# Folding the scale of the last feed-forward product into its weights, joining the last projection to it, shortening two chunks and splitting the last store

**Profiler page.** How to read it: one execution, slowest core, us unless ns; L and a number is a source line. 1 busy time by engine, 2 the same in 40 slices (tenths; PEclk the granted TensorE clock), 3 DMA queues, 4 the chain that set the end, 5 groups by cost and what they waited for, 6 DMA issues and landing times.

```text
span 636.0 us, 11391 instructions
## 1 busy us (share of the span) xinstructions
PE 587.0 (92%) x4063; PEld 346.6 (54%) x4063; DVE 384.4 (60%) x1044; ACT 455.0 (72%) x608; POOL 142.9 (22%) x172
## 2 busy tenths in 40 slices
PE   4669999999999999999897899799989999999997
PEld 3324334444343334333334487378768888887886
DVE  7885855546444353475416764777576576675854
ACT  2368997999989999888666365556757575666672
POOL 2043222020110021103600745102013131323131
PEclk9779999999999999999989999999999999999999
DMA  7112002013422220300317220200000000000000
GB/s 225 30 34 68 2 2 68 0 40 109 162 101 101 85 83 1 102 34 14 103 26 222 66 76 38 76 2 0 1 0 2 2 18 0 2 18 1 18 2 16
DMA packets 31159, 31.00 MB, mean 49 GB/s; under 512 B 6896, under 2 KB 21008, under 8 KB 31104
## 3 DMA queue, kind: packets, MB, share of 16 engines
q1 hardware_dynamic: 29856, 27.71, 14.0%
q0 software_dynamic: 1248, 2.57, 1.1%
HBM read 13.44 MB, written 12.89 MB: 41 GB/s over the span
## 4 chain that ended last, share of the span: by engine, by line
PE 63%; DVE 19%; ACT 6%; issue 6%; POOL 2%; DMA 2%; SPq 2%; DVEq 0%; POOLq 0%; ACTq 0%
PE ps L1319 18%; PE ps L1300 8%; PE ps L92 5%; PE ps L94 4%; PE ps L93 4%; PE ps L1626 2%; PE ps L1396 2%; PE ps L1383 2%; PE ps L1212 1%; DVE r L2469 1%; DVE r L2401 1%; PE ps L1496 1%; DVE r L2398 1%; SPq L713 1%; PE ps L1388 1%
## 5 line engine op out<-in xcount | busy, mean ns | idle before, releaser
L959 ACT ACTIVATE r<-ps 128x1024 f32<-128x1024 f32 x272 | 258.3, 1034 | 36.3 <-PE ps L1300 32.7
L1319 PE MATMUL ps<-r 128*32 128x512 f32 (+3 forms) x1280 | 148.7, 551 | 2.2 <-DVE r L2041 0.9
L839 POOL TENSOR_SCALAR_AFFINE_SELECT r<-r 128x512 f32<-128x512 f32 (+1 forms) x80 | 46.9, 589 | 221.4 <-ACT r L959 221.3
L1300 PE MATMUL ps<-r2r 32*128 32x512 f32 (+3 forms) x640 | 79.2, 453 | 8.6 <-DMA r2r<-r2r 4.5
L1300 PEld LDWEIGHTS ps<-r2r 32*128 32x128 f32 x640 | 34.5, 184 | 51.2 <-issue 22.7
L877 POOL TENSOR_TENSOR r<-r 128x512 f32<-128x512 f32 x16 | 23.4, 1462 | 134.8 <-ACT r L1137 134.8
L1319 PEld LDWEIGHTS ps<-r 128*32 128x32 f32 x1280 | 27.9, 109 | 42.8 <-issue 30.4
L94 PE MATMUL ps<-r2r 128*128 128x512 f32 x112 | 44.2, 395 | 0.0
L93 PE MATMUL ps<-r2r 128*128 128x512 f32 (+1 forms) x96 | 35.8, 373 | 0.0
L817 POOL DMA_INDIRECT rows_by_expert<-r x16 | 17.7, 1109 | 63.5 <-DVE r L1956 59.6
L1137 ACT ACTIVATE r<-r 128x512 f32<-128x512 f32 x16 | 10.1, 632 | 30.3 <-DVE r L2469 30.3
(11 more groups left out here) (408 smaller groups left out, 1240.2 us busy)
## 6 DMA issues: line engine op xcount, KB each, us to landing
rows_by_expert<-r SPq DMA_DIRECT2D x34, 258.0 KB, 2.5
r2r<-r2r SPq DMA_DIRECT2D x60, 64.0 KB, 2.0
r<-in_f_W SPq DMA_DIRECT2D x1, 2048.0 KB, 9.4
r<-rows_by_expert SPq DMA_DIRECT2D x23, 64.5 KB, 1.9
res<-in_x SPq DMA_DIRECT2D x4, 256.0 KB, 4.5
r<-in_g_h1T SPq DMA_DIRECT2D x1, 1024.0 KB, 5.6
r<-in_g_h2T SPq DMA_DIRECT2D x1, 1024.0 KB, 7.8
r<-rows_by_token SPq DMA_DIRECT2D x4, 256.0 KB, 3.9
```

The costliest lines, as they stand in the source:

```text
L839: pool.affine_select(blk, blk, pattern, ALU.is_ge, nothing, base=0, channel_multiplier=-1).then_inc(s_msk, 1)
L959: act.activation(probs[:, n % PBUFS, :, :], ps[:, b:b + 2, :], ACT.Exp).then_inc(s_exp, 1)
L1300: m = pe.matmul(ps[:, 2 * (n % SBUFS) + h, at:at + TB - query], kst[32 * j:32 * j + 32, group, P * kt:P * kt + P], qst[32 * j:32 * j + 32, ...
L1319: m = pe.matmul(ps[32 * j:32 * j + 32, 6, query:TB], vp[:, kt, group, :], probs[:, (2 * v + j // 2) % PBUFS, j % 2, at:at + TB - query], s ...
```

**Old kernel.**

| what | before |
|---|---|
| time, median of 3 runs (range) | 635.24 us (633.25 to 636.52) |
| profiled execution: its own time, its span | 637.8 us, 636.0 us |
| busy: TensorE, VectorE, ScalarE, GpSimd | 92%, 60%, 72%, 22% |
| granted TensorE clock, share of full speed | 0.978 |
| chain that ended last: TensorE, VectorE, ScalarE | 63%, 19%, 6% |
| last stores `out<-res`, 256 KB each, issue to landing | 2.3 us |
| transfers `r2r<-r2r`, 64 KB each, issue to landing | 2.0 us |
| DMA issue of the last store on SyncE's queue, start | 633.32 us |

**Computes.**

```python
# state-space part, per token t
h = h * dA_t[:, :, None, None] + dtx_t[..., None] * B_t[:, :, None, :]    # h0 = 0
y_t = einsum('bhpn,bhn->bhp', h, C_t)
...
y = (y + D * x) * silu(z);  out = y @ out_proj_w.T
# feed-forward part
_tlin = lambda x, w, s: einsum('bsi,oi->bso', x, w) * s
h = silu(_tlin(x, w1_w, w1_s)) * _tlin(x, w2_w, w2_s)
h = gelu(_tlin(h, h1_w, h1_s));  h = gelu(_tlin(h, h2_w, h2_s))
return _tlin(h, w3_w, w3_s)          # the down product; w3_s has one value per output column
```

**Patch.** The scale `w3s_bc` is multiplied once into the weights `f3`, and `down_added` becomes one addition of the bank to `res`. In the last block the fourth tile's down product goes to bank 3, and the last chunk's projection is accumulated onto it there; VectorE adds the first three tiles, then the fourth, and two stores follow. The first chunk leaves out the products with the zero state, the last one the state update that nobody reads.

```diff
--- before.py
+++ after.py
@@ -294,7 +294,6 @@
         fa = r2[:, 6660:8708].rearrange("p (k t) -> p k t", k=FO)
         fb = r2[:, 8708:10756].rearrange("p (k t) -> p k t", k=FO)
         fth = r2[:, 10756:11780].rearrange("p (b t) -> p b t", b=2)
-        fst = r2[:, 11780:12292].rearrange("p (i d) -> p i d", i=TPB)
         PAD = KW - 1
         xsTh, xsTl = r2r[:, 6660:6660 + PAD + T], r2r[:, 8711:8711 + PAD + T]
         xs = r2[:, 10762:11786].rearrange("p (i d) -> p i d", i=2 * TPB)
@@ -790,9 +789,12 @@
 
             for b in range(NB):
                 sp.wait_ge(s_fin, b + 1)
-                sp.dma_start(out[TB * b:TB * b + TB, :].rearrange("(i p) d -> p i d", p=P),
-                             res[:, TPB * b:TPB * b + TPB, :]).then_inc(s_out, 16)
-            sp.wait_ge(s_out, 16 * NB)
+                n = TPB if b < NB - 1 else TPB - 1
+                sp.dma_start(out[TB * b:TB * b + P * n, :].rearrange("(i p) d -> p i d", p=P),
+                             res[:, TPB * b:TPB * b + n, :]).then_inc(s_out, 16)
+            sp.wait_ge(s_fin, NB + 1)
+            sp.dma_start(out[T - P:T, :], res[:, NT - 1, :]).then_inc(s_out, 16)
+            sp.wait_ge(s_out, 16 * (NB + 1))
 
 
         @block.gpsimd
@@ -876,6 +878,9 @@
                 pool.wait_ge(s_cx, 2 * i + 1)
                 pool.tensor_tensor(mm[:, b], ed[:, b], along(gm[:, b, :], NH), ALU.mult).then_inc(s_cm, 1)
                 pool.wait_ge(s_ce, 2 * i + 2)
+                if not i:
+                    pool.sem_inc(s_cm, 1)
+                    continue
                 pool.tensor_tensor(cs[:, b], ec[:, b], along(CT[:, P * i:P * i + P], NH), ALU.mult
                                    ).then_inc(s_cm, 1)
 
@@ -1622,9 +1627,19 @@
                 bank_free(("DOWN", b, 0))
                 pe.wait_ge(s_fg3, FO * (b + 1))
                 for i in range(TPB):
+                    joined = TPB * b + i == NCH - 1
+                    dst = ps[:, 3, 0:D] if joined else ps[:, ffn_bank("DOWN", b, 0), P * i:P * i + P]
+                    if joined:
+                        pe.wait_ge(s_ca, NCH - 1)
                     for k in range(FO):
-                        m = pe.matmul(ps[:, ffn_bank("DOWN", b, 0), P * i:P * i + P], fc[k][:, P * i:P * i + P],
-                                      f3[:, k, :], start=(k == 0), stop=(k == FO - 1))
+                        m = pe.matmul(dst, fc[k][:, P * i:P * i + P], f3[:, k, :], start=(k == 0),
+                                      stop=(k == FO - 1 and not joined))
+                    if TPB * b + i == NCH - 2:
+                        m.then_inc(s_f4, 1)
+                if b == NB - 1:
+                    pe.wait_ge(s_cg, NCH)
+                    for m_ in range(MI):
+                        m = pe.matmul(dst, yg[:, (NCH - 1) % 2, m_, :], owT[:, m_, :], start=False, stop=(m_ == MI - 1))
                 m.then_inc(s_f4, 1)
 
             def chunk(i):
@@ -1647,11 +1662,13 @@
                 pe.wait_ge(s_ch, i + 1)
                 for h in range(NH):
                     dst = ps[PD * (h % 2):PD * (h % 2) + PD, 2, P * (h // 2):P * (h // 2) + P]
-                    pe.matmul(dst, dtx[:, b, h, :], mm[:, b, h, :], start=True, stop=False)
-                    m = pe.matmul(dst, hst[:, h, :], cs[:, b, h, :], start=False, stop=True)
+                    m = pe.matmul(dst, dtx[:, b, h, :], mm[:, b, h, :], start=True, stop=(i == 0))
+                    if i:
+                        m = pe.matmul(dst, hst[:, h, :], cs[:, b, h, :], start=False, stop=True)
                 m.then_inc(s_cy, 1)
-                pe.matmul(ps[:, 2, DI:2 * DI], btd[:, i, 0:P], dtw[:, b].rearrange("p h d -> p (h d)"),
-                          start=True, stop=True).then_inc(s_cst, 1)
+                if i < NCH - 1:
+                    pe.matmul(ps[:, 2, DI:2 * DI], btd[:, i, 0:P], dtw[:, b].rearrange("p h d -> p (h d)"),
+                              start=True, stop=True).then_inc(s_cst, 1)
 
             def projected(i):
                 pe.wait_ge(s_cg, i + 1)
@@ -1694,7 +1711,6 @@
                     if o < FO - 1:
                         chunk_units(SLOT(b, FO + o))
                 down(b)
-            projected(NCH - 1)
 
 
         @block.vector
@@ -2280,6 +2296,7 @@
                 step.mark(dve.tensor_reduce(row_sums, ident.rearrange("p (q h) -> p q h", h=NH), X_AXIS, ALU.add))
                 step.mark(dve.tensor_reduce(head_row, ident.rearrange("p (q h) -> p h q", h=NH), X_AXIS, ALU.add))
                 step.mark(dve.tensor_scalar(owT, owT, 0.5, None, ALU.mult))
+                step.mark(dve.tensor_tensor(f3, f3, along(w3s_bc, FO), ALU.mult))
                 step.mark(dve.tensor_scalar(d2, d2, 0.5, None, ALU.mult))
                 step.mark(dve.tensor_scalar(hconvb, convb, 0.5, None, ALU.mult))
                 step.mark(dve.tensor_scalar(w1sh, w1s, 0.5, None, ALU.mult))
@@ -2475,22 +2492,29 @@
             def weighted(i):
                 b = i % 2
                 step.settle()
+                if i == NCH - 1:
+                    dve.sem_inc(s_cx, 1)
+                    return
                 dve.wait_ge(s_ce, 2 * i + 1)
                 dve.tensor_tensor(dtw[:, b], dtx[:, b], over(ed[:, b, :, P - 1], PD), ALU.mult).then_inc(s_cx, 1)
 
             def state_carried(i):
                 b = i % 2
-                dve.wait_ge(s_cst, i + 1)
-                dve.wait_ge(s_ce, 2 * i + 2)
-                step.mark(dve.tensor_tensor(hst, hst, over(ec[:, b, :, P - 1], PD), ALU.mult))
+                if i < NCH - 1:
+                    dve.wait_ge(s_cst, i + 1)
+                    dve.wait_ge(s_ce, 2 * i + 2)
+                    step.mark(dve.tensor_tensor(hst, hst, over(ec[:, b, :, P - 1], PD), ALU.mult))
+                else:
+                    dve.wait_ge(s_cy, NCH)
                 if i >= 2:
                     dve.wait_ge(s_co, i - 1)
                 for m_ in range(MI):
                     step.mark(dve.scalar_tensor_tensor(yg[:, b, m_, :], xc[:, m_, P * i:P * i + P], d2[:, m_:m_ + 1],
                                                        ps[:, 2, P * m_:P * m_ + P], ALU.mult, ALU.add))
                 step.settle()
-                dve.tensor_tensor(hst, hst, ps[:, 2, DI:2 * DI].rearrange("p (h d) -> p h d", h=NH), ALU.add
-                                  ).then_inc(s_ch, 1)
+                if i < NCH - 1:
+                    dve.tensor_tensor(hst, hst, ps[:, 2, DI:2 * DI].rearrange("p (h d) -> p h d", h=NH), ALU.add
+                                      ).then_inc(s_ch, 1)
                 dve.tensor_tensor(yg[:, b], yg[:, b], z2[:, :, P * i:P * i + P], ALU.mult).then_inc(s_cg, 1)
 
             def chunk_added(i):
@@ -2499,12 +2523,12 @@
 
             def down_added(b):
                 dve.wait_ge(s_f4, b + 1)
-                dve.tensor_tensor(fst, ps[:, ffn_bank("DOWN", b, 0), :].rearrange("p (i d) -> p i d", i=TPB),
-                                  along(w3s_bc, TPB), ALU.mult).then_inc(s_fr, 1)
+                dve.wait_ge(s_ca, TPB * b + TPB - 1)
+                n = TPB if b < NB - 1 else TPB - 1
+                blk = res[:, TPB * b:TPB * b + n, :]
+                dve.tensor_tensor(blk, blk, ps[:, ffn_bank("DOWN", b, 0), 0:D * n].rearrange("p (i d) -> p i d", i=n),
+                                  ALU.add).then_inc(s_fr, 1)
                 dve.wait_ge(s_fr, b + 1)
-                dve.wait_ge(s_ca, TPB * b + TPB - 1)
-                blk = res[:, TPB * b:TPB * b + TPB, :]
-                step.alone(dve.tensor_tensor(blk, blk, fst, ALU.add))
 
             def finished(b):
                 dve.wait_ge(s_ca, TPB * (b + 1))
@@ -2543,8 +2567,10 @@
                         up_gated(b + 1, o - FO)
             state_carried(NCH - 1)
             down_added(NB - 1)
-            chunk_added(NCH - 1)
-            finished(NB - 1)
+            dve.sem_inc(s_fin, 1)
+            dve.wait_ge(s_f4, NB + 1)
+            dve.tensor_tensor(res[:, NT - 1, :], res[:, NT - 1, :], ps[:, 3, 0:D],
+                              ALU.add).then_inc(s_fin, 1)
 
 
 # ---- launch: one core. The host lays the arrays out (transposes, columns, column order) ----
```

**Outcome.** Run time stayed within half a per cent, down by 0.43%.

| what | before | after |
|---|---|---|
| time, median of 19 runs each (range) | 636.86 us (633.25 to 640.69) | 633.34 us (631.65 to 636.89) |
| ratio, 95% interval | 1 | 0.9957 (0.9938 to 0.9976) |
| profiled execution: its own time, its span | 637.8, 636.0 us | 633.61, 631.8 us |
| busy: TensorE, VectorE, ScalarE, GpSimd | 92%, 60%, 72%, 22% | 92%, 60%, 72%, 23% |
| granted TensorE clock, share of full speed | 0.978 | 0.981 |

A forecast was written before the change was run, and what follows sets the result against it. The prediction took one chain at the kernel's end as the bound: TensorE's last products, VectorE's operations, one store. Gains of 1.4 and 0.3 us, less a 0.2 us charge, gave 633.7 us, range 631.7 to 635.8.

The forecast's parts named there:

- The end of VectorE: Kernel's tail: three VectorE operations behind the projection shrink to one 0.29 us add, ending near 631.85 instead of 633.24, 1.4 us.
- the predicted 0.4: Last chunk: without its 0.63 us state product, down begins near 627.1 instead of 627.51, limited by the last Gelu.
- The store: Kernel's end: the last store carries 64 KB in place of 256 KB, 2.0 against 2.3 us, saving 0.3 us.
- The charge of 0.2 us for the weight multiply: Expert stage: one VectorE multiply of the 128x512 weights, about 0.7 us, slack likely, so 0.2 us charged.
- The first chunk and the three earlier blocks: First chunk's dropped work brings nothing, its chain running through ScalarE and VectorE; three earlier scalings are hidden behind TensorE.
- The strongest way to the other side: Weight multiply fully exposed, two stores queuing, shifted instructions costing a microsecond at each block's engine handovers: 637.5 us.
- The sum: Whole kernel: the tail's gains of 1.4 us at VectorE's end and 0.3 us at the store, together 1.7 us.

**Why the prediction was right, and which of its terms were mis-sized.**

The main cause of the 0.43% is that the work behind the last Gelu got shorter, by 2.25 us in the traces: VectorE ends 5.58 us behind that Gelu's start in place of 7.01, and the span ends 1.94 us behind VectorE in place of 2.76. The measured 2.7 us (1.5 to 4.0) hold that; the rest isn't told apart from the scatter of the runs.

- **The end of VectorE, predicted 1.4 us earlier, came 1.43 us earlier.** Taken apart: the scale folded into the weights, alone, gave 0.72 us, one operation of 0.69 us less behind the last product; the two chunks shortened, alone, gave 0.43 us. What is left, 0.28 us, falls to adding three tiles during the fourth and joining the projection; this part is a difference and was not run by itself. The chain bears it out: an addition of 0.70 us left it, and the projection, 0.46 us, came in.
- **The 0.43 us of the last chunk fits the predicted 0.4, but not by the predicted parts.** The prediction let the down product start 0.4 us earlier, held back by the last Gelu, and keep its length of 3.58 us. At its weight load, from which the prediction reckoned, the start moved by 0.31 us (0.97 us behind that Gelu's start in place of 1.28). On the chain of waits it moved by 0.62 us (1.04 in place of 1.66), and the product grew to 3.77 us, its first four products taking 0.71 us in place of 0.61. So the fit is in part luck. That the Gelu is what holds the product isn't shown: the weight load starts 0.28 us behind the Gelu's end, and the chain comes to it straight from the chunk's output products.
- **The store was mis-sized.** The prediction gave 0.3 us for a last store of 64 KB in place of 256 KB. It took that from 64 KB transfers of another kind in the kernel before, between buffers, at 2.0 us. The store of 64 KB itself landed in 1.5 us against 2.3 us, and the gain was 0.82 us. With the stores joined again 0.86 us were given back. With one tile stored first and three last the span ended 2.45 us behind VectorE, so the size of the last store set it, not its place behind another.
- **The charge of 0.2 us for the weight multiply was not paid.** The multiply took 0.69 us at 372.08 us of the profile after. ScalarE was 1.93 us ahead of the kernel before just ahead of it (368.46 against 370.39) and 2.03 us ahead a hundred microseconds later: nothing was lost. VectorE's next operation on what ScalarE had written began 1.09 us behind ScalarE's start in place of 0.41, and slack took that up. With the fold alone, too, ScalarE was 3.58 us behind the kernel before just ahead of the multiply and 3.50 us behind at a table load some 50 us later.
- **The first chunk and the three earlier blocks brought nothing, as predicted.** From the first to the last Gelu of the stage it is 155.16 us before, 155.24 us after and 155.15 us with only the chunks shortened, though the first chunk's output products came 0.25 us behind the first Gelu in place of 1.17. Of the chain in this stage TensorE has about 75 us of 155 in the profile after, VectorE 29, ScalarE 26 and GpSimd 11. That what one engine drops is taken up by the order of another is a reading of this chain, not a test.
- **The strongest way to the other side didn't come.** The prediction had priced an exposed multiply, stores that queue and slower handovers at 637.5 us. The second store was issued in 0.34 us and landed in 1.5 us with the first a microsecond ahead; the four blocks took 155.24 us in place of 155.16.
- **The sum**, 1.7 us less the charge of 0.2, gave 633.7 us from 635.24; the median was 633.34. The traces' sum is 2.25 us, and the difference of 0.75 us is the store (0.5) and the charge (0.2). That 633.7 lies so close to 633.34 is in part luck: 635.24 was the median of three runs, and that of nineteen was 636.86, from where the same sum gives 635.4 and the traces' sum 634.6.

The profiles' own difference, 4.2 us, would have been a wrong witness. Of it 1.95 us were there at the start of the last Gelu; at a table load at 340 us, ahead of every changed instruction, the changed kernel led by 2.68 us. And the kernel with only its last two stores divided otherwise started the last Gelu 4.09 us later than the changed kernel did. Whether moved code adds or takes a little on the mean is left open by the interval.

**What to carry to other kernels.**

Behind the last large product, every operation in series is paid in full (0.72 us here for one of 0.69), while the same saving in the middle of a kernel with three busy engines may be worth nothing: look first at what stands between the last matrix product and the last byte. Let the last store carry less (64 KB in place of 256 KB here), and price it by stores of that size, not by other transfers. Where runs scatter by 1%, measure a gain of 0.3% in the trace from a landmark just ahead of the edit, and let kernels that differ only behind that landmark show how much the part ahead of it varies.

**What the runs showed of the hardware.**

The end of the span lay 1.94 us behind VectorE for a last store of 64 KB, 2.45 us for 192 KB and 2.76 to 2.80 us for 256 KB. The step from 64 to 256 KB is 0.82 to 0.86 us. Size is not all that counts: a store of 256 KB in the middle of the kernel before, issued at 559.34 us, landed after 4.2 us, the one at its end after 2.3; what held the former was not looked into. The Trainium skill (DMA: Bandwidth & Descriptors, section "Anatomy of one DMA — SWDGE (gpsimd) path") splits a transfer issued by GpSimd into a fixed part of about 2.0 us and the bytes at 436 GB/s; an estimate by that page is 0.45 us for the same 192 KB. These stores, issued by SyncE, had landed 1.5 us after issue at 64 KB and paid nearly twice that estimate for the bytes; the measurement decides here.

The scatter goes in part with TensorE's granted clock. Between 25 and 50 us the mean granted clock was 0.84 of full speed in the changed kernel and 0.70 in the one with its last three tiles stored last, which does the same work up to there; 1 is 2.4 GHz, and the lower level is 1.2 GHz. TensorE was busy 17.74 and 17.75 us of the 25, with 139 and 117 recorded products; by 83 us ScalarE was 3.2 us later in the second. The longest runs with the fold alone and with one store, 640.68 and 640.41 us, both had a mean granted clock of 0.968 over the span, where their runs near 633.6 us had 0.981 to 0.986. But the shortest and the longest run of the changed kernel, 631.65 and 636.89 us, both had 0.981: the clock's mean does not account for the whole of the scatter.
